# Output projection moved behind the next batch's transposition and second state product; residual behind the modulation

### Which function is being tuned?

```python
h = layernorm(x) * (1 + ca) + sa
n = rmsnorm(h) * norm1_scale
q, k = phi(rope(n @ Wq + bq)), phi(rope(n @ Wk + bk))
v, g = n @ Wv + bv, sigmoid(n @ Wg + bg)
# per chunk of 64 tokens, per head: S += k^T v, Z += sum k
o = g * (q @ S) / (q @ Z + 1e-6)
h = h + o @ Wo + bo                      # the residual x1
h = h + moe(rmsnorm(h) * norm2_scale)    # 8 experts, top 2, capacity 640
x = x + ga * h
```

### What does the change do?

Three blocks move, and their step numbers are shifted to match. On TensorE the output projection of a batch goes from the end of a step to the next step, behind that step's transposition and second state product and ahead of its spread biases and key, value and gate projections. On VectorE the residual goes from the end of a step behind the modulation (scale and shift) of h in the next. On ScalarE the squares of h now come ahead of the squares of x1. No arithmetic is added or removed.

```diff
--- before.py
+++ after.py
@@ -551,6 +551,15 @@
                     act.activation(xa[:, tiles_of(g), TH], ldiff[:, 0:TPB * GROUPS[g][1]], ACT.Tanh, scale=0.5).then_inc(tanh_ok, 1)
                 if live(key, 2):
                     act.activation(qexp[:, :], qa[:, :], ACT.Exp).then_inc(qexp_ok, 1)
+                if live(key, 0):
+
+                    act.wait_ge(h_ok, s + 1)
+                    wait(act, r1_ok, s - 1)
+                    wait(act, ms1_ok, s)
+                    for t in range(TPB):
+                        ins = act.activation(junk[:, t, :], h[:, j, t, :], ACT.Square, scale=float(C) ** -0.5,
+                                             accum_out=ms1[:, q, t:t + 1])
+                    ins.then_inc(ms1_ok, 1)
                 if live(key, 3):
 
                     act.wait_ge(x1_ok, s - 2)
@@ -560,15 +569,6 @@
                         ins = act.activation(junk2[:, t, :], x1_row(s - 3, t), ACT.Square, scale=float(C) ** -0.5,
                                              accum_out=ms2[:, tile:tile + 1])
                     ins.then_inc(ms2_ok, 1)
-                if live(key, 0):
-
-                    act.wait_ge(h_ok, s + 1)
-                    wait(act, r1_ok, s - 1)
-                    wait(act, ms1_ok, s)
-                    for t in range(TPB):
-                        ins = act.activation(junk[:, t, :], h[:, j, t, :], ACT.Square, scale=float(C) ** -0.5,
-                                             accum_out=ms1[:, q, t:t + 1])
-                    ins.then_inc(ms1_ok, 1)
                 if live(key, 1):
 
                     act.wait_ge(vg_mm, s)
@@ -828,6 +828,10 @@
                     dve.wait_ge(h_step, s + 1)
                     dve.tensor_tensor(h[:, j, :, :], h[:, j, :, :], rows[:, q, 0:C].unsqueeze(1).to_broadcast([P, TPB, C]),
                                       ALU.add).then_inc(h_ok, 1)
+                if live(key, 3):
+
+                    dve.wait_ge(ao_mm, s - 2)
+                    dve.tensor_tensor(xa[:, TPB * (s - 3):TPB * (s - 2), 0:C], ao_ps, h[:, (j + 1) % 4, :, :], ALU.add).then_inc(x1_ok, 1)
                 if key in (2, 3, 4):
                     norm_bias(key - 1)
                 if key == 0:
@@ -898,10 +902,6 @@
                     wait(dve, num_mm, s - 1)
                     dve.tensor_tensor(state[:, 0:2, :], kv_ps[:, 0, :, :], mask,
                                       ALU.mult).then_inc(stateA_ok, 1)
-                if live(key, 2):
-
-                    dve.wait_ge(ao_mm, s - 1)
-                    dve.tensor_tensor(xa[:, TPB * (s - 2):TPB * (s - 1), 0:C], ao_ps, h[:, (j + 2) % 4, :, :], ALU.add).then_inc(x1_ok, 1)
                 if s - 3 in ENDS and not live(key, 1):
                     route_top(ENDS[s - 3])
                 if key in (0, 1, 2):
@@ -1096,6 +1096,21 @@
                     pe.wait_ge(v_ok, s)
                     wait(pe, stateB_ok, s - 1)
                     kv_second(1 - q).then_inc(kvB_mm, 1)
+                if live(key, 2):
+
+                    if key == 2:
+                        pe.wait_ge(modT_ok, 1)
+                        pe.wait_ge(ld_o, 16)
+                    pe.wait_ge(oT_ok, s - 1)
+                    wait(pe, x1_ok, s - 2)
+                    if s - 3 in ENDS and route_bank(ENDS[s - 3]) == 7:
+                        pe.wait_ge(raw_ok, ENDS[s - 3] + 1)
+                    if s - 4 in ENDS and route_bank(ENDS[s - 4]) == 7:
+                        pe.wait_ge(slot_ok, ENDS[s - 4] + 1)
+                    spread_bias(ao_ps, slice(B_O, B_O + C))
+                    for t in range(TPB):
+                        ins = pe.matmul(ao_ps[:, t, :], oT[:, q, P * t:P * t + P], wo[:, :], start=False, stop=(t == TPB - 1))
+                    ins.then_inc(ao_mm, 1)
                 if live(key, 0):
 
                     if key == 0:
@@ -1190,21 +1205,6 @@
                     kv_first(q).then_inc(kvA_mm, 1)
                 if key == 0:
                     modulation_columns()
-                if live(key, 1):
-
-                    if key == 1:
-                        pe.wait_ge(modT_ok, 1)
-                        pe.wait_ge(ld_o, 16)
-                    pe.wait_ge(oT_ok, s)
-                    wait(pe, x1_ok, s - 1)
-                    if s - 2 in ENDS and route_bank(ENDS[s - 2]) == 7:
-                        pe.wait_ge(raw_ok, ENDS[s - 2] + 1)
-                    if s - 3 in ENDS and route_bank(ENDS[s - 3]) == 7:
-                        pe.wait_ge(slot_ok, ENDS[s - 3] + 1)
-                    spread_bias(ao_ps, slice(B_O, B_O + C))
-                    for t in range(TPB):
-                        ins = pe.matmul(ao_ps[:, t, :], oT[:, 1 - q, P * t:P * t + P], wo[:, :], start=False, stop=(t == TPB - 1))
-                    ins.then_inc(ao_mm, 1)
 
             attention_phase(pe, step)
```

### What did one profiled run look like?

One profiled execution on the slowest core, in us unless ns is written; L12 is line 12 of the kernel. 1 busy time (PEld: TensorE's weight loads), 2 busy tenths in 40 slices (PEclk: granted clock), 3 DMA queues, 4 the chain that ended last, 5 costly groups with the idle time before them and its releaser, 6 DMA issues.

```text
span 345.8 us, 5679 instructions
## 1 busy us (share of the span) xinstructions
PE 271.2 (78%) x1621; PEld 195.7 (57%) x1621; DVE 223.0 (64%) x792; ACT 172.4 (50%) x511; POOL 153.2 (44%) x161
## 2 busy tenths in 40 slices
PE   2497879999999999740069999999940199999994
PEld 1164546666666667430048888888740146777754
DVE  3989869999898998840045456665522785875233
ACT  3356748777777876430025434334300367656740
POOL 3222131867677686677500555555751632231000
PEclk9879989999999999955569999999985579999999
DMA  7979745333433311011140443233113533111112
GB/s 230 240 190 212 218 137 146 115 113 126 162 128 107 117 40 34 31 50 55 47 117 30 141 129 126 83 120 115 48 38 125 180 97 109 40 30 30 33 30 61
DMA packets 41323, 36.15 MB, mean 105 GB/s; under 512 B 3457, under 2 KB 37010, under 8 KB 41293
## 3 DMA queue, kind: packets, MB, share of 16 engines
q1 hardware_dynamic: 33740, 27.11, 27.5%
q0 software_dynamic: 3328, 6.59, 5.6%
q10 hardware_dynamic: 4224, 2.10, 2.0%
HBM read 20.16 MB, written 15.99 MB: 105 GB/s over the span
## 4 chain that ended last, share of the span: by engine, by line
PE 62%; DVE 13%; issue 8%; DMA 6%; POOL 6%; ACT 2%; SPq 1%; POOLq 0%; DVEq 0%; ACTq 0%
PE ps L1228 9%; PE ps L1240 9%; PE ps L1281 9%; PE ps L1273 9%; PE ps L1073 5%; POOL slots L442 3%; PE ps L1123 3%; PE ps L1206 3%; DMA xs<-slots 2%; PE ps L1067 2%; PE ps L1156 2%; DVE qab L885 2%; PE ps L1082 2%; PE ps L1083 2%; DMA ac<-pairs 1%
## 5 line engine op out<-in xcount | busy, mean ns | idle before, releaser
L442 POOL DMA_INDIRECT slots<-xa,row_u x64 | 64.5, 1007 | 28.4 <-issue 15.1
L492 POOL DMA_INDIRECT pairs<-ys,slot_tok x40 | 41.2, 1031 | 49.0 <-issue 29.7
L615 ACT ACTIVATE hid<-ps,bcol 128x384 f32<-128x384 f32 x64 | 30.4, 525 | 63.9 <-PE ps L1228 63.5
L1240 PEld LDWEIGHTS ps<-w,hid 128*128 128x128 f32 x320 | 39.7, 192 | 2.3 <-issue 1.0
L1240 PE MATMUL ps<-w,hid 128*128 128x128 f32 x320 | 40.0, 275 | 0.7 <-issue 0.7
L1228 PE MATMUL ps<-xeT,w 128*128 128x256 f32 (+1 forms) x128 | 39.9, 441 | 0.4 <-DVE xeT L932 0.4
L1281 PEld LDWEIGHTS ps<-f,hid 128*128 128x128 f32 x256 | 31.0, 192 | 10.4 <-ACT hid L645 6.4
L1273 PE MATMUL ps<-hT,f 128*128 128x512 f32 x64 | 34.2, 640 | 1.5 <-ACT hT L633 1.5
L1281 PE MATMUL ps<-f,hid 128*128 128x128 f32 x256 | 32.9, 278 | 0.8 <-ACT hid L645 0.8
L645 ACT ACTIVATE hid<-ps,vec 128x512 f32<-128x512 f32 x32 | 21.9, 684 | 22.8 <-PE ps L1273 22.8
L918 DVE TENSOR_SCALAR xs<-xs 128x128 f32<-128x128 f32 x40 | 8.7, 294 | 32.9 <-DMA xs<-slots 32.9
(11 more groups left out here) (159 smaller groups left out, 594.5 us busy)
## 6 DMA issues: line engine op xcount, KB each, us to landing
w<-in_w SPq DMA_DIRECT2D x16, 256.0 KB, 4.4
pairs<-res SPq DMA_DIRECT2D x8, 512.0 KB, 4.1
ac<-pairs SPq DMA_DIRECT2D x8, 512.0 KB, 3.9
slots<-empty SPq DMA_DIRECT2D x8, 330.0 KB, 7.5
xs<-slots SPq DMA_DIRECT2D x8, 330.0 KB, 4.1
x<-in_x SPq DMA_DIRECT2D x4, 512.0 KB, 6.7
out<-res ACTq DMA_DIRECT2D x8, 256.0 KB, 2.2
rows<-mod_rows SPq DMA_DIRECT2D x14, 128.0 KB, 3.3
```

What stands on the lines that cost most here:

```text
L442: pool.indirect_dma_start(slot_d[:, :], bass.IndirectOffsetOnAxis(row_u[:, t, k:k + 1], 0), xa[:, t, :], None, bounds_check=SLOTS - 1, oob ...
L492: pool.indirect_dma_start(pair_d[:, :], bass.IndirectOffsetOnAxis(slot_tok[q][:, t:t + 1], 0), ys[q][:, t, :], None, bounds_check=TOPK * T ...
L615: act.activation(hid[:, q, k, a:b], ps[:, 2 + 2 * (k % 2) + i, 0:b - a], ACT.Gelu, bias=bcol[:, q, k:k + 1]).then_inc(gelu_ok, 1)
L1240: ins = pe.matmul(ps[:, 6 + i, at:at + P], hid[:, q, k, P * t:P * t + P], w2[:, q, k, :], start=(k == 0), stop=(k == HB - 1))
```

### What were the times without the change?

| | before |
|---|---|
| median of 3 runs | 347.9 us (347.25 to 348.08) |
| profiled execution, time / span | 347.6 us / 345.8 us |
| TensorE matmul busy | 271.2 us (78%) |
| VectorE busy | 223.0 us (64%) |
| ScalarE busy | 172.4 us (50%) |
| GpSimd busy | 153.2 us (44%) |
| chain that ended last, PE / DVE / issue | 62% / 13% / 8% of the span |

### What did the forecast say?

TensorE's stalls were taken to bound the sixteen attention batches: about +0.45 us in each of seven steps without a router decision, +3.2 us, plus +0.5 to 1 us at the end, gave 351.8 us (range 349.0 to 355.5).

### Faster or slower?

The edit cost 0.75% of the run time.

| | before | after |
|---|---|---|
| median, 7 runs each | 348.13 us (347.25 to 349.41) | 350.42 us (349.23 to 352.06) |
| ratio after / before | | 1.0075 (95% interval 1.0055 to 1.0096) |
| profiled execution, time / span | 347.6 / 345.8 us | 349.2 / 347.4 us |
| TensorE matmul busy | 271.2 us | 273.1 us |

The kernel became slower by 2.3 us. A second set of 8 runs of the same kernel, beside 17 of the one before, gave 351.19 against 347.24 us, ratio 1.0098 (1.0068 to 1.0128). The profiled execution of the change is its fastest of the first set, and 1.6 us slower than that of before; the traces explain these 1.6 us, and not the rest of the distance between the medians.

The account below looks back on a forecast made before the run.

Parts of the forecast that it names:

- The sum of 3.9 us: Whole kernel: +3.2 us from attention steps without a decision and +0.5 to 1 us at the end, forecast 351.8 us.
- the wait: TensorE before the transposition, steps without a router decision: 0.45 us of new idle time each, with the projection moved away.
- the tail: End of attention: last residual stands behind a router decision on VectorE, last scatters start later, +0.5 to 1 us.
- 0.39 us: Distance from a ScalarE result to TensorE's start (90.30 to 90.69), used to put the transposition at about 89.18.
- Steps with a router decision: TensorE: the 0.40 us wait for raw logits goes, an equal wait replaces it, transposition starting at about 96.51.
- 3.2 us: Attention steps: about +0.45 us in each of seven steps without a router decision, +3.2 us in sum.
- GpSimd's power just hidden: Reordered ScalarE squares put the router's power on GpSimd later by about a microsecond, judged to be just hidden.
- The expert part keeps its length: After attention: the expert and feed-forward parts keep their length.

### Why was the prediction right, and where its sizes were off?

The prediction was 351.8 us (349.0 to 355.5), slower; the kernel measured 350.42 us, slower by 0.75%. It said that the output projection had filled the time in which TensorE would have waited for the normalised rows, and that its new place, behind the transposition, had almost nothing left to fill. That mechanism is what the runs showed. The sum of 3.9 us was too long: the wait and the tail were taken too large, the tail even with the wrong sign, and 0.5 us at the start of the pipeline were missed.

**The main cause: a wait in front of the transposition, and 0.85 us of projection in the ring behind it.** In the changed kernel the transposition starts 0.05 us after ScalarE's rows in every step (89.73 to 89.78 us), and a step without a router decision takes 7.67 us instead of 7.33. From the first state product to the transposition it is 0.57 us less (0.85 instead of 1.42), from there to the projections into keys, values and gates 0.91 us more (2.62 instead of 1.71).

Making the rows 0.77 us later lengthened every step of the changed kernel by the whole 0.77 us (359.4 us), but the steps of the kernel before by only 0.20 and 0.05 us (351.8 us, of which about 2 us stay open). Making them earlier, ahead of a copy on ScalarE, brought the steps without a decision back to 7.33 us and the kernel to 348.5 us, beside 351.2 us for the change. Putting the second state product into the wait brought the kernel to 347.4 us, against 350.4 with the wait and 348.1 before. Not all of this gain is the wait: in the traces 1.80 us of it came in the eleven steady steps and 1.05 us before them, where TensorE had a higher granted clock (1.00 against 0.57 at 48 to 52 us).

There is a limit to it, too: another wait ends last as soon as this one goes. With the second state product in the wait, steps with a decision fell to 7.33 us, but those without stayed at 7.65 us, as TensorE then waited 0.33 us for the router's choice, a one-hot table that VectorE makes. In the changed kernel this table is ready 0.06 us before TensorE uses it (86.89 and 86.95 us), so that VectorE's order lies level with the wait for the rows. With the rows made ahead of the copy, steps with a decision rose to 7.82 us, behind GpSimd's power and the copy. A pair of steps took 15.12 us before, 15.34 in the change, 14.98 and 15.15 with these two edits.

**The size of the wait: 0.34 us a step, forecast as 0.45.** This term was mis-sized. I took 0.39 us as the time from a ScalarE result to the start of TensorE, from a weight load that had stood idle for 0.39 us with ScalarE as its releaser. But the products ahead of that load ran until 90.77 us, past its start at 90.69; the load had been idle because the product side was busy. Where TensorE really waited, the distance was 0.05 us (89.73 to 89.78 us; 90.44 to 90.49 in the kernel before with late rows). The other end was wrong in the opposite direction: TensorE would have been free 0.57 us after the first state product's start at 87.99, at 88.56, not at 88.73: 0.57 us is what lay between its start and that of the next product where nothing was waited for, with the second state product put behind it (79.87 to 80.44 us). The two errors leave 0.28 us of wait (88.84 less 88.56). Another 0.05 us is the second state product, which starts 0.27 us after the transposition's start instead of 0.22 (82.12 to 82.39 against 82.08 to 82.30), as the transposition no longer overlaps the product ahead of it. The Trainium skill, page "Perfetto Trace Analysis", section "DVE / Act Engine Instruction (TENSOR_ADD, Activation, etc)", puts the reported end of such an instruction behind the acknowledgement of its last write, with only the semaphore's way left. By that rule a follower starts almost at once; the trace agrees with 0.05 us.

**Steps with a router decision: forecast as even, measured 0.12 us shorter.** The wait of 0.40 us for the raw logits did turn into a wait for the rows, but a smaller one. The rows end at 96.12 us, and with the true 0.05 us the transposition can start 0.28 us ahead of where the projection started, at 96.45; against that, the projection adds 0.91 us in its new place where it had taken 0.75 us from its start to the transposition's (96.45 to 97.20). So the steady steps cost 1.43 us in eleven (6 x 0.34 less 5 x 0.12). By the forecast's 0.45 us these eleven would have cost 2.7 of its 3.2 us.

**GpSimd's power just hidden: right in the steady steps, missed at the start.** In the changed kernel the power ends at 81.16 and the rows start at 81.38, 0.22 us clear. But at the third batch the first router power stands on GpSimd ahead of the reciprocal deviation of the last quarter of x, for which the numerator product waits by way of VectorE. The later residual moved this power from 42.75 to 43.68 us, and the numerator product of the third batch from 45.97 to 46.89; 0.52 us of that were left at the fifth batch.

**The tail: forecast 0.5 to 1 us later, measured 0.16 us shorter.** The last projections started 1.95 us later, the last scatter 1.83 us, the first expert product 1.79 us. The residual did fall behind a router decision, but GpSimd's row of scatters, 1.27 us from start to start, was already what bound the tail. It had one wait of 0.38 us in it, for the squares of the last residual (150.78 us), and in the changed kernel, whose row came later, none (152.65 us).

**The expert part keeps its length: right in the trace, not in all runs.** It took 168.6 us before and 168.4 after in the traced executions. In a second traced execution of the changed kernel TensorE's granted clock stood at 0.69 instead of 0.88 at 180 to 185 us, just behind the first expert products, and the kernel took 0.8 us more. The medians differ by 2.3 us in one set and by 3.95 us in the other, where the first trace shows 1.6 us; that the clock makes up part of the difference is argued and not shown, as the slower executions were not traced.

**The move on VectorE is not free by itself, which the prediction did not see.** With the residual and the squares moved and TensorE's order left alone, the kernel took 352.3 us (350.45 to 352.71), no less than with the whole change. The residual had filled time in which VectorE would have waited for the second state product. Behind the modulation it leaves 0.21 us of that wait open and delays the router's choice, for which TensorE waited 0.17 us: a step without a decision took 7.49 us instead of 7.33. The start lost 3.2 us, part of it at half clock. In the whole change TensorE comes to the use of the choice 0.97 us later in the step (4.83 us after the transposition's start instead of 3.86) and does not wait for it. So the two halves of the change do not add: from the residual's move alone to the whole change is only 0.06 us more a pair of steps (15.28 to 15.34). What ends last in the changed kernel is the wait for the rows, as the later rows show; that the cost would vanish with TensorE's order restored alone is refuted.

### What carries over to other kernels?

In this kernel an engine that looked full hid the waits that its own order covered. Before moving a block out, ask what result arrives while it runs: here the next batch's rows, and the block was the only filler ahead of them. A block that goes into a ring of dependences adds its length there, unless it takes the place of a wait: the 0.85 us of projection added 0.91 us behind the transposition, and only 0.57 us came back ahead of it. A block that is ready can be moved to the front of the longest wait; then look which wait ends last next, as it was the router's choice here, and took back half of the gain. And take a distance between engines only from a place where the follower was truly idle, in its matmuls as well as its weight loads.

### What was not expected of the hardware?

With the residual and the squares moved alone, TensorE stood for 3.49 us at 44.5 to 48 us (2.09 us before). It then ran at a granted clock of 0.67 in 48 to 52 us and 0.50 in 52 to 56 us, where the kernel before had 0.84 and 1.00. From the numerator product to the projections of the fifth batch took 8.82 us instead of 7.57, so 1.25 us more came behind a wait 1.4 us longer. That the length of the wait did it is not shown: with the second state product ahead of the transposition, a wait of 2.79 us was followed by a granted clock of 1.00, and the same distance took 5.98 us. The Trainium skill, page "TensorE: Matmul & The Clock Gate", section "Part 1: The HAM clock gate (the "warmup" mystery)", names two states of the clock, 1.2 GHz after idleness and 2.4 GHz when busy, and says that where the return falls varies from run to run. The traces agree: a wait of 2.64 us stands ahead of the numerator product in both traces of the changed kernel, and the stretch from 48 to 52 us had a clock of 0.57 in one and 0.75 in the other.
